# Moving the edge bias, the high parts and the zeroing of the accumulators between engines in a graph kernel's front

**Profiler page.** One profiled execution on the slowest core, in us unless ns is written; L12 is line 12 of the kernel. 1 busy time (PEld: TensorE's weight loads), 2 busy tenths in 40 slices (PEclk: granted clock), 3 DMA queues, 4 the chain that ended last, 5 costly groups with the idle time before them and its releaser, 6 DMA issues.

```text
span 2199.0 us, 54946 instructions
## 1 busy us (share of the span) xinstructions
PE 1844.0 (84%) x18497; PEld 1536.2 (70%) x18497; DVE 1611.0 (73%) x3832; ACT 1099.9 (50%) x2356; POOL 1331.7 (61%) x1357
## 2 busy tenths in 40 slices
PE   0297888888878788888679999999999999962897
PEld 0176766766666677777568998898989888952465
DVE  6687776767777688999626777777777777865664
ACT  4565555545555444444345566556665666530321
POOL 4677777777777777777525565565665655641411
PEclk9999999999999999999889999999999999985999
DMA  6445555555555567788600111101101111031300
GB/s 197 135 139 154 150 147 156 149 151 151 150 150 154 152 208 253 233 261 272 176 10 6 44 43 33 43 29 48 43 29 43 43 33 43 29 100 52 112 23 28
DMA packets 173989, 240.39 MB, mean 109 GB/s; under 512 B 39841, under 2 KB 135969, under 8 KB 173776
## 3 DMA queue, kind: packets, MB, share of 16 engines
q0 software_dynamic: 40816, 112.57, 17.5%
q1 hardware_dynamic: 115232, 107.40, 15.8%
q10 hardware_dynamic: 17856, 19.28, 2.6%
HBM read 189.02 MB, written 50.12 MB: 109 GB/s over the span
## 4 chain that ended last, share of the span: by engine, by line
PE 50%; POOL 11%; DMA 11%; issue 10%; DVE 10%; ACT 3%; SPq 1%; DVEq 1%; POOLq 0%; ACTq 0%
PE ps L1213 23%; POOL arena L672 10%; PE ps L1196 6%; PE ps L1225 5%; DMA arena<-gather_table,arena 4%; PE ps L1078 4%; PE ps L1329 3%; DMA arena<-in_wall 3%; PE ps L1342 3%; DMA xn_rows<-arena 2%; PE ps L1182 1%; PE ps L1058 1%; DVE arena L1479 1%; DVE acc L1487 1%; ACT big L757 1%
## 5 line engine op out<-in xcount | busy, mean ns | idle before, releaser
L672 POOL DMA_INDIRECT arena<-gather_table,arena x784 | 752.9, 960 | 247.0 <-issue 220.1
L1213 PE MATMUL ps<-arena,big 128*128 128x256 f16 (+1 forms) x4800 | 525.5, 270 | 0.0
L1078 PE MATMUL ps<-arena 128*128 128x128 f16 x6272 | 399.3, 224 | 134.7 <-DMA arena<-gather_table,arena 76.4
L1078 PEld LDWEIGHTS ps<-arena 128*128 128x128 f16 x6272 | 370.0, 100 | 179.5 <-issue 135.0
L1213 PEld LDWEIGHTS ps<-arena,big 128*128 128x128 f16 x4800 | 459.5, 98 | 50.9
L698 POOL TENSOR_TENSOR arena<-arena 128x512 f32<-128x512 f32 (+1 forms) x150 | 201.1, 1340 | 255.7 <-ACT arena L913 250.3
L806 ACT ACTIVATE arena<-ps 128x512 f16<-128x512 f32 x392 | 232.1, 592 | 223.3 <-PE ps L1058 223.0
L907 ACT ACTIVATE arena<-ps,b 128x256 f32<-128x256 f32 (+1 forms) x400 | 170.1, 490 | 341.9 <-PE ps L1196 167.3
L1479 DVE SCALAR_TENSOR_TENSOR arena<-ps,arena 128x512 f16<-128x512 f32 x392 | 258.2, 684 | 103.3 <-ACT arena L806 101.8
L791 ACT ACTIVATE ps<-arena 128x512 f32<-128x512 f32 x392 | 235.2, 600 | 117.4 <-DVE arena L1479 115.5
L1058 PE MATMUL ps<-arena 64*128 64x256 f32 x1568 | 227.9, 409 | 10.3 <-ACT ps L791 7.2
(11 more groups left out here) (213 smaller groups left out, 2521.2 us busy)
## 6 DMA issues: line engine op xcount, KB each, us to landing
arena<-in_ea SPq DMA_DIRECT2D x196, 128.0 KB
arena<-gather_table,arena POOLq DMA_INDIRECT x784
chosen_rows<-arena SPq DMA_DIRECT2D x48, 256.0 KB, 2.3
arena<-in_wall SPq DMA_DIRECT2D x16, 512.0 KB
split_weights<-arena SPq DMA_DIRECT2D x16, 512.0 KB
big<-in_x SPq DMA_DIRECT2D x7, 896.0 KB, 7.1
gather_table<-arena SPq DMA_DIRECT2D x7, 896.0 KB, 4.8
arena<-in_x SPq DMA_DIRECT2D x49, 128.0 KB, 2.8
```

The lines of the kernel that those rows point to most:

```text
L672: g.indirect_dma_start(xg[:, e, :], None, table, bass.IndirectOffsetOnAxis(idx[:, e:e + 1].bitcast(mybir.dt.uint32), 0))\
L1078: i_ = mm(psS[:, c * W:(c + 1) * W], rows, oh[j % 2][:, e, :], start=e == 0 and part == 0, stop=e == GE - 1 and part == 1)
L1213: i_ = mm(pZ[b][:, k * NW:k * NW + cols(g)], w2[:, a_, c * H + j * P:c * H + (j + 1) * P], aT1[:, b_, c * NW:c * NW + cols(g)], start=c == ...
```

**Starting point.**

| | us |
|---|---|
| median of 3 runs | 2200.98 (2197.02 to 2201.39) |
| profiled execution, its own time | 2200.86 |
| profiled execution, span of the core | 2199.0 |
| PE busy | 1844.0 (84%) |
| DVE busy | 1611.0 (73%) |
| POOL busy | 1331.7 (61%) |
| ACT busy | 1099.9 (50%) |

**Task.**

```python
xn = layernorm(x)                       # 6250 rows of 256, padded to 49 tiles of 128
# GNN branch
e   = relu(edge_attr @ ee_w1 + ee_b1) @ ee_w2 + ee_b2
agg = segment_sum(xn[src] + e, dst)     # 100000 edges, sorted by dst
h   = (1 + eps) * xn + xn + agg         # self loops
... two hidden layers of 1024 with layernorm, one output layer, residual, layernorm
# plus linear attention on xn (8 heads), then
x = x + gnn + mix
x = x + ffn(layernorm(x))               # for the 3124 rows with the largest router weight
```

**Patch.** The bias add moves from Pool to VectorE, between the next batch's statistics and the previous batch's low part; Pool keeps the powers. ScalarE takes the batches one at a time (normalise, then high part) where it had normalised two ahead. Of the four planes of `acc`, Pool zeroes plane 2 and VectorE plane 0 at the very start; ScalarE zeroes plane 1 and half of plane 3 before its first batch and the other half of plane 3 behind its last. Before, Pool zeroed planes 2 and 3 and ScalarE planes 0 and 1, all behind the last batch.

```diff
 (Pool)
-            def biased(b):
-
-                pool.wait_ge(s.xn_done, BATCH * (b + 1))
-                if b == 0:
-                    pool.wait_ge(s.dst_in, 48)
-                g.tensor_tensor(xb[b % 2], xb[b % 2], b2row.unsqueeze(1).broadcast_to((P, BATCH, C)), ALU.add)\
-                    .then_inc(s.xb_done, 1)
-
-            power(0)
+            for h in range(ZERO):
+                at = slice(h * pl.wid // ZERO, (h + 1) * pl.wid // ZERO)
+                g.memset(acc[:, CC, at], 0.0).then_inc(s.acc_init, 1)
             for b in range(NBATCH):
-                if b + 1 < NBATCH:
-                    power(b + 1)
-                biased(b)
-            for c in range(CC, 2 * CC):
-                for h in range(ZERO):
-                    at = slice(h * pl.wid // ZERO, (h + 1) * pl.wid // ZERO)
-                    g.memset(acc[:, c, at], 0.0).then_inc(s.acc_init, 1)
+                power(b)
 (ScalarE)
-            normalize(0)
-            normalize(1)
+            wide = pl.wid // 2
+
+            def zero(c, h):
+
+                a_.activation(acc[:, c, h * wide:(h + 1) * wide], mh[:, 0:1].broadcast_to((P, wide)), ACT.Copy, scale=0.0)\
+                    .then_inc(s.acc_init, 1)
+
+            act.wait_ge(s.mh_done, 1)
+            zero(1, 0)
+            zero(1, 1)
+            zero(CC + 1, 0)
             for b in range(NBATCH):
+                normalize(b)
                 high(b)
-                if b + 2 < NBATCH:
-                    normalize(b + 2)
-            act.wait_ge(s.dst_in, 48)
-            wide = pl.wid // P // 2
-            for c in range(CC):
-                for h in range(2):
-                    a_.activation(acc[:, c, h * wide * P:(h + 1) * wide * P].rearrange("p (a b) -> p a b", b=P),
-                                  ident[:].unsqueeze(1).broadcast_to((P, wide, P)), ACT.Copy, scale=0.0)\
-                        .then_inc(s.acc_init, 1)
+            zero(CC + 1, 1)
 (VectorE)
+            def biased(b):
+
+                dve.wait_ge(s.xn_done, BATCH * (b + 1))
+                if b == 0:
+                    dve.wait_ge(s.dst_in, 48)
+                v.tensor_tensor(xb[b % 2], xb[b % 2], b2row.unsqueeze(1).broadcast_to((P, BATCH, C)), ALU.add)\
+                    .then_inc(s.xb_done, 1)
+
+            for h in range(ZERO):
+                at = slice(h * pl.wid // ZERO, (h + 1) * pl.wid // ZERO)
+                v.memset(acc[:, 0, at], 0.0).then_inc(s.acc_init, 1)
             statistics(0)
             for b in range(NBATCH):
                 dve.wait_ge(s.rs_done, b + 1)
...
                 if b + 1 < NBATCH:
                     statistics(b + 1)
+                biased(b)
                 if b:
                     low(b - 1)
             low(NBATCH - 1)
...
-            dve.wait_ge(s.acc_init, CC * ZERO + 2 * CC)
+            dve.wait_ge(s.acc_init, 2 * ZERO + 4)
```

**Outcome.** Change in run time: -0.85%.

The kernel takes 2182.44 us (median of 4, 2180.0 to 2184.67) against 2201.18 us (median of 4): a ratio of 0.9915, 95% interval 0.99 to 0.9931, 18.7 us less. The profiled execution took 2184.67 us, its span is 2182.9 us.

The account below looks back on a forecast made before the run. Pool's nearly unbroken issue of 784 gathers was taken to pace the edge stage. The front's 8 us plus 2 us credited for TensorE's earlier start sum to 10 us less: 2191 us, range 2184 to 2198.

Parts of the forecast that it names:

- the sum of the front: Before the gathers: 10.8 + 3.5 + 6 x 8.1 + 9.3 is 72.2 us at the cast, against 80.2 us, 8 us earlier.
- The chain itself: One new batch: normalise 3.55, bias add 1.9, low part 1.9 and scale 0.2 us, together 7.6 us.
- VectorE's memsets in front of the statistics: At the start: four memsets before the first statistics, partly hidden under the first load, allowed 3.5 us.
- the power's hold on VectorE and for later row loads: In each new batch: 0.5 us allowed on top of the 7.6 us chain, making 8.1 us.
- The last batch: End of the front: the last batch with both low parts, put at 9.3 us.
- as Pool paces the stage, I credit 2 us: Edge stage: TensorE starts some 14 us earlier, 6 us beyond the front's 8; only 2 us of those 6 count.
- The lead: TensorE's start against the gathers': the cast falling from 7.78 to about 1.2 us brings it 6 us more.
- What moves the first gather moves the end of the edge stage nearly one for one: Edge stage: Pool issues 784 gathers almost without a pause, so a shift of the first, at 87.90 us, reaches the end.
- The strongest way to the other side: Front: VectorE's memsets stall behind Pool's, add and row loads stretch batches to 9.5 us; 2203 us, chance of slower 0.03.

**Why the prediction was right in its direction and too small.**

**The main cause of the measured 18.7 us is the bias add's move from Pool to VectorE, with ScalarE's batches one by one.** Those two alone, with the zeroing left behind the batches, made the kernel 15.3 us faster (ratio 0.9938, 0.9921 to 0.9955). Before, VectorE's low part stood behind Pool's add in every batch and took 4.67 us, and it also waited for ScalarE's high part. One batch of before, from one normalise to the next, and the seventh normalise:

```profile
29.66 3.55 ACT L757 ACTIVATE big<-big,arena 128x256 f32<-128x256 f32 x7 [4.82 <-DVE arena L1380]
...
33.11 1.68 ACT L763 ACTIVATE arena<-big 128x1792 f16<-128x1792 f32 x1
34.83 4.67 DVE L1373 TENSOR_TENSOR arena<-big,arena 128x1792 f16<-128x1792 f32 x1 [2.10 <-ACT arena L763]
...
39.61 3.55 ACT L757 ACTIVATE big<-big,arena 128x256 f32<-128x256 f32 x7 [4.82 <-DVE arena L1380]
...
69.46 3.55 ACT L757 ACTIVATE big<-big,arena 128x256 f32<-128x256 f32 x7 [4.82 <-DVE arena L1380]
```

Its chain is normalise 3.55, high part 1.68, low part 4.67 and scale 0.15 us, 9.95 us with small overlaps. In the new chain the add (2.02 us) has taken the place of the high part, which now runs beside the low part, and the low part takes 2.02 us: 3.55 + 2.02 + 2.02 + 0.16, 7.65 us with the same overlaps. From the first normalise to the seventh that makes 45.8 us where it was 58.7 us, 12.9 us less. The end of the last batch gives 1.3 us more and VectorE's memsets cost 1.5 us, so the cast begins 12.6 us earlier, and the first gather goes from 87.90 to 75.18 us. The move and ScalarE's order were not taken apart.

**The step that failed, for the larger part: the sum of the front, "8 us earlier at the cast"; 12.6 us were measured.** The chain itself, forecast with 7.6 us, was right. What was wrong were allowances put on it. For VectorE's memsets in front of the statistics the prediction put 3.5 us, and 1.5 us were measured at the first normalise, because most of them fitted under the first load. For the power's hold on VectorE and for later row loads it put 0.5 us a batch; the add took 2.02 us beside the power, as the low part did with Pool idle, and the period was 7.63 us instead of 8.1 us, so that six periods gave back 2.8 us. The last batch was forecast with 9.3 us and took 9.5 us. 2.0 + 2.8 - 0.2 is the missing 4.6 us.

**The other step that failed: "as Pool paces the stage, I credit 2 us" of the 6 us by which TensorE's start gains on the gathers'.** TensorE's first edge matmul came 19.7 us earlier, 6.9 us more than the gather, and that is no mere slack. With the zeroing moved alone the first gather stayed at 88.42 us, TensorE started 6.4 us earlier, and the kernel was 3.9 us faster (1.1 to 5.9 us by its interval). With TensorE alone held back by 4.5 us in the changed kernel 5.3 us were lost. So both starts count. How the lead turns into time is a reading, not shown step by step: Pool also waits for TensorE during the gathers, 14.6 and 14.2 us in the two traces of before and 7.0 and 8.5 us in the two after the change, so an engine that issues almost without a pause is not the only one that paces the stage. With the zeroing moved alone, at the same lead as in the whole change, that wait was 12.6 us, so these waits don't settle it.

The lead also came about otherwise than forecast. The prediction put it down to the cast, which did fall from 7.78 to 0.69 us, and did not name ScalarE's zeroing, which in the kernel before ended at 89.21 us and held TensorE's first matmuls; they ended at 91.28 us, and those that need the cast began at 91.39 us, so neither alone set the start:

```profile
78.08 11.13 ACT L775 ACTIVATE acc<-ident 128x3200 f32<-128x3200 f32 x4
...
89.44 1.84 PE L992 MATMUL ps<-big 128*128 128x1 f32 x8 [89.44 <-ACT big L780]
```

With the bias and the order moved alone the cast was free as well (0.69 us), but ScalarE still zeroed behind the batches, and TensorE's first edge matmul stayed 16.0 us behind the first gather, where it was 16.1 us before and is 9.2 us with the whole change. That the lead came out near the forecast 6 us is luck in so far: the change happens to move both.

Of the 8.7 us between forecast and result the front's sum is 4.6 us and TensorE's lead, by 3.9 us in place of 2, about 1.9 us. The other 2 us lie within the intervals, and no run says where they come from. The two parts add up, 15.3 + 3.9 = 19.2 us, to the 18.7 and 19.1 us that the whole change gave in its two timings.

**"What moves the first gather moves the end of the edge stage nearly one for one": right, as far as it goes.** With the gathers alone held back by 9.5 us the kernel lost 10.2 us by the medians and 7.2 to 7.7 us between the traced executions.

**The strongest way to the other side, VectorE's memsets stalled behind Pool's as the cast was, did not come.** The two ran side by side, VectorE's one every 1.67 us. That Pool's memsets stall the cast and not the memset, the add or the low part was seen in the runs: in the kernel with the bias and the order moved alone, low part and add took 2.02 and 2.03 us in the middle of Pool's eight memsets. The Trainium skill says as much of the cast, the add and the low part in "SBUF — State Buffer", section "Who interferes with whom": a VectorE copy or cast may enter a mode with two ports, and then it and any Pool instruction exclude each other, while an instruction with two SBUF inputs contends only with a Pool instruction that reads SBUF, not with one that only writes. The traces agree: cast beside memsets 7.78 us against 0.69 us, low part beside Pool's add 4.67 us against 2.02 us beside its memsets. They don't show the exclusion for every Pool instruction that reads SBUF, as the last section tells of the power.

**What stays open** is the exact worth of TensorE's start: 3.9 us for 6.4 us with the zeroing moved alone, 5.3 us for 4.5 us with TensorE's first edge matmul held back, with intervals some 5 and 7 us wide. Single traces can't settle it: two executions of the kernel before differ by 8.2 us between first and last gather (998.5 and 1006.7 us) and by 3.4 us from there to the steady loop of the layers (144.0 and 140.6 us), where the granted clock was 0.87 and 0.90. The 4.3 us that the first pair of traces showed in that last stretch can therefore not be put down to the change: the second pair differs there by 0.3 us the other way. With the zeroing moved alone the last gather came no earlier (1086.4 us) than in the first trace of the kernel before, so where its 3.9 us arise is not seen.

**What to carry to other kernels.**

Where two engines work side by side, look for an operation whose time holds another engine's: here a 3.35 us add on Pool cost VectorE 4.67 - 2.02 = 2.65 us in every batch. VectorE did it itself in 2.02 us, which took the place of a 1.68 us step in the chain, so that a batch became 2.3 us shorter. Zeroing belongs where its engines would otherwise wait for the first load, but follow every engine that the next stage needs to its start, not the busiest one alone: here the cast and ScalarE's zeroing both ended late, and freeing one would not have been enough. And read a gain of a few us from the medians of several runs: two executions of the kernel before differed by 8.2 and 3.4 us in single stretches.

**What the runs showed of the hardware.**

Pool's add of 1792 columns held VectorE's low part to its end: 4.67 us against 2.02 us. Pool's power of 7 columns, 1.48 us long, did not hold VectorE's add, which has two SBUF inputs, when the power began 0.44 us before it: 2.02 us. The other way round there is a hold. With the bias and the order moved alone the add twice began first, by 0.15 and 0.17 us, and the power then took 3.23 and 3.18 us and ended 1.35 and 1.33 us behind the add:

```profile
14.56 2.03 DVE L1367 TENSOR_TENSOR big<-big 128x1792 f32<-128x1792 f32 x1
14.71 3.23 POOL L641 TENSOR_TENSOR arena<-big,mh 128x7 f32<-128x7 f32 x1 [3.96 <-DVE big L1354]
```

At the passage from the edge stage to the layers TensorE's granted clock falls to 0.5, its lower level of 1.2 GHz, for some stretches. In the first trace of the kernel before it fell between 1085 and 1090 us, where TensorE was busy for 1.03 us of 5; it waited 4.59 us, until 1090.62 us, for gathered rows. The clock was 0.5 from 1090 to 1105 us:

```profile
1085.00:1090.00 5.00, 1.03 (x19) 0.85 (x16) 1.06 (x2) 0.00 (x0) 1.89 (x2) 0.88 0.54 82
1090.00:1095.00 5.00, 3.60 (x32) 3.33 (x32) 0.65 (x2) 0.00 (x0) 0.00 (x0) 0.50 0.01 3
1095.00:1100.00 5.00, 2.02 (x10) 1.46 (x11) 2.27 (x5) 0.63 (x1) 0.00 (x0) 0.50 0.39 125
1100.00:1105.00 5.00, 2.98 (x16) 2.18 (x15) 2.43 (x7) 0.00 (x0) 0.00 (x0) 0.50 0.26 90
```

How much of the stretch goes at that level differs between executions of one kernel: the mean was 0.87 over 144.0 us in one and 0.90 over 140.6 us in the other. Whether the clock made the first one longer, or longer waits lowered its clock, is not shown.
